# Reordering the weight setup of a decoder layer: q and k centred ahead of x's transposes, v and the small weights behind k's first quarter

### What does this kernel compute?

```python
x = x + attn(layernorm(x))             # 16 heads of 64, rotary q and k, causal softmax, W_qkv and W_out
x = x + cross_attn(layernorm(x), ctx)  # 16 heads of 8, biases, no mask
x = x + ffn(layernorm(x))              # sign(weights) matmul, times scale, plus bias, clipped to +-100
```

### What does the change do?

Only the setup and the first two steps of each list differ; the loop's body is the same. It does six things:

1. SyncE loads the identity and q's weights first, then both tiles of x, then the rotary tables, k's weights, the five small loads, v's weights.
2. VectorE makes `centre` ahead of everything.
3. TensorE turns the rotary tables and centres q and k ahead of step -1, and so ahead of both transposes of x.
4. ScalarE rounds q's and k's weights ahead of all copies of x's transposes (behind `xn` of tile 1).
5. TensorE centres v behind K0, waits until VectorE has split v (a new semaphore `v_split`), centres the two small weights, and goes on with Q1. VectorE splits v and copies the small weights behind its first four rotary products (`q_cos`, `q_sin`, `k_sin`, `k_cos`) instead of ahead of the statistics of tile 2.
6. A wait of VectorE that its own order already covers goes.

```diff
             sp.dma_start(ident[:], ident_in).then_inc(ident_loaded, 16)
             sp.dma_start(w_raw[0], w_q).then_inc(w_in[0], 16)
+            for par in range(2):
+                sp.dma_start(x_in[par][:], x[par * P:(par + 1) * P, :]).then_inc(x_loaded[par], 16)
             for table in range(2):
...
-            sp.dma_start(x_in[1][:], x[P:2 * P, :]).then_inc(x_loaded[1], 16)
+            sp.dma_start(w_raw[1], w_k).then_inc(w_in[1], 16)
             for dst, src in small_loads:
                 sp.dma_start(dst, src).then_inc(small_in, 16)
-            sp.dma_start(w_raw[1], w_k).then_inc(w_in[1], 16)
...
                     projection_t(k0_psum, 1, 0).then_inc(t_k0, 2)
+                    if not b1.exists(2):
+                        pe.wait_ge(rope_ready, 1)
+                        centred(2)
+                        pe.wait_ge(fw_ready, 1)
+                        pe.wait_ge(v_split, 1)
+                        mm(REST[:, 0:D], centre[:], cwq_raw[:], start=True, stop=True)
+                        mm(REST[:, D:2 * D], centre[:], fw_raw[:], start=True, stop=True).then_inc(rest_centred, 1)
...
                     transpose(x_psum_a[:, 0:P], xn[0][a0.par][:], ident[:]).then_inc(t_xT, 1)
-                    if not a0.exists(2):
...
+            pe.wait_ge(rope_loaded, 4 * 16)
+            for table in range(2):
...
+            last.then_inc(rope_turned, 1)
+            pe.wait_ge(centre_ready, 1)
+            for of in SPLIT_ORDER[0:2]:
+                centred(of)
             run(pe, step, 6)
...
                     nc.scalar.activation(xn[0][b1.par][:], x_in[b1.par][:], ACT.Identity, scale=rstd_x[:, b1.par:b1.par + 1]).then_inc(a_xn[0], 1)
+                    if not b1.exists(2):
+                        for i, of in enumerate(SPLIT_ORDER[0:2]):
+                            act.wait_ge(w_centred, i + 1)
+                            copy(w_hi[of][:], SPLIT_SLOT[of][:]).then_inc(w_high, 1)
...
                         nc.vector.tensor_copy(rope_s[:], SPLIT_SLOT[2][:, SEQ:2 * SEQ]).then_inc(rope_ready, 1)
+                        for i, of in enumerate(SPLIT_ORDER[0:2]):
+                            dve.wait_ge(w_high, i + 1)
+                            tt(w_lo[of][:], SPLIT_SLOT[of][:], w_hi[of][:].bitcast(F32), ALU.subtract).then_inc(w_split, 1)
...
                     times(k_cos[0], k0_psum, rope_c).then_inc(d_k0, 2)
+                    if not b2.exists(2):
+                        dve.wait_ge(w_high, 3)
+                        tt(w_lo[2][:], SPLIT_SLOT[2][:], w_hi[2][:].bitcast(F32), ALU.subtract).then_inc(v_split, 1)
+                        dve.wait_ge(rest_centred, 1)
+                        nc.vector.tensor_copy(cwq[:], REST[:, 0:D])
+                        nc.vector.tensor_copy(fw[:], REST[:, D:2 * D]).then_inc(rest_split, 1)
...
+            dve.wait_ge(ident_loaded, 16)
+            ts(centre[:], ident[:], 1.0, 1.0 / D, ALU.mult, ALU.subtract).then_inc(centre_ready, 1)
             run(dve, step, 6)
```

More of the change, by code:

```diff
@@ L151, in decoder_layer @@
         SWAPS = 4 * 16
-        act_setup, pool_setup, centre_ready, w_centred, w_high, w_split = map(
-            sem, ["act_setup", "pool_setup", "centre_ready", "w_centred", "w_high", "w_split"])
+        act_setup, pool_setup, centre_ready, w_centred, w_high, w_split, v_split = map(
+            sem, ["act_setup", "pool_setup", "centre_ready", "w_centred", "w_high", "w_split", "v_split"])
         fw_doubled, fw_ready, rest_centred, rest_split, rope_turned, rope_ready = map(
@@ L253, in decoder_layer @@
         REST = slot[1][:, BANK:2 * BANK]
-        FIRST_IN = [(w_split, 1), (w_split, 3), (w_split, 2), (ident_loaded, 16), (ident_loaded, 16)]
+        FIRST_IN = [(w_split, 1), (rest_split, 1), (w_split, 2), (ident_loaded, 16), (ident_loaded, 16)]
         def read_out(held, me, s):
@@ L298, in _ @@
         def _(sp):
-            sp.dma_start(x_in[0][:], x[0:P, :]).then_inc(x_loaded[0], 16)
             sp.dma_start(ident[:], ident_in).then_inc(ident_loaded, 16)
             sp.dma_start(w_raw[0], w_q).then_inc(w_in[0], 16)
+            for par in range(2):
+                sp.dma_start(x_in[par][:], x[par * P:(par + 1) * P, :]).then_inc(x_loaded[par], 16)
             for table in range(2):
@@ L506, in step @@
                     if not a2.exists(2):
-                        pe.wait_ge(w_split, 3)
+                        pe.wait_ge(v_split, 1)
                     projection(v_psum_a, a2).then_inc(t_v, 1)
@@ L706, in step, with centred @@
                     transposes(probs_t_psum_a, probs[a2.par]).then_inc(t_pT, 1)
+            def centred(of):
+                pe.wait_ge(w_in[of], 16)
+                for to, cols in zip(halves(SPLIT_SLOT[of]), halves(w_raw[of])):
+                    last = mm(to, centre[:], cols, start=True, stop=True)
+                last.then_inc(w_centred, 1)
+            pe.wait_ge(rope_loaded, 4 * 16)
+            for table in range(2):
+                last = transpose(SPLIT_SLOT[2][:, table * SEQ:(table + 1) * SEQ],
+                                 rope_raw[:, table, :, :].rearrange("p a d -> p (a d)"), ident[0:SEQ, 0:SEQ])
+            last.then_inc(rope_turned, 1)
+            pe.wait_ge(centre_ready, 1)
+            for of in SPLIT_ORDER[0:2]:
+                centred(of)
             run(pe, step, 6)
@@ L757, in step @@
                     copy(xnT_hi[:, own(a1)], x_psum_a[:, 0:P]).then_inc(a_xT, 1)
[L758 to L761, removed]
                 if b5.exists():
@@ L918, in step @@
                     nc.vector.bn_aggr(mv_x[:, a1.par, :], stats[0][a1.par][:]).then_inc(d_mv[0], 1)
-                    if not a1.exists(2):
-                        dve.wait_ge(ident_loaded, 16)
-                        ts(centre[:], ident[:], 1.0, 1.0 / D, ALU.mult, ALU.subtract).then_inc(centre_ready, 1)
                 if b1.exists():
@@ L935, in step @@
                         nc.vector.scalar_tensor_tensor(fw_raw[:], fw_raw[:], 1.0, fscale[:], ALU.subtract, ALU.mult).then_inc(fw_ready, 1)
[L936 to L942, removed]
                 if a4.exists():
@@ L1001, in step @@
                     dve.wait_ge(x_loaded[a0.par], a0.landed)
-                    if not a0.looped:
-                        if a0.exists(2):
-                            dve.wait_ge(d_mv[0], a0.n - 1)
                     nc.vector.bn_stats(stats[0][a0.par][:], x_in[a0.par][:]).then_inc(d_stats[0], 1)
```

### What does the profiler show before the change?

The page is one execution under the profiler, slowest core; times in us unless marked ns, Lnnn a source line. Parts: engine busy times, 40 slices in busy tenths (PEclk is TensorE's granted clock), DMA queues, the critical chain, the costliest instruction groups (busy, mean ns, idle before and its releaser), DMA issues.

```text
span 958.2 us, 44881 instructions
## 1 busy us (share of the span) xinstructions
PE 912.8 (95%) x18386; PEld 812.6 (85%) x18386; DVE 845.3 (88%) x1291; ACT 646.4 (67%) x1350; POOL 808.1 (84%) x1032
## 2 busy tenths in 40 slices
PE   4699999999999999999999999999999999999885
PEld 2588888988998899889889998998899899889763
DVE  2779999999999999999999999999999999999752
ACT  2146776777677677767767776677777767767763
POOL 1567888989988998999898999988999999898845
PEclk9899999999999999999999999999999999999997
DMA  4544444433444433334443333444433344443100
GB/s 127 129 104 107 118 118 97 110 94 88 105 119 116 115 95 93 90 94 120 117 119 96 94 95 88 115 118 118 106 95 95 88 104 120 115 112 96 44 12 15
DMA packets 81810, 95.83 MB, mean 100 GB/s; under 512 B 14560, under 2 KB 64864, under 8 KB 81760
## 3 DMA queue, kind: packets, MB, share of 16 engines
q1 hardware_dynamic: 81760, 95.12, 40.9%
HBM read 15.37 MB, written 4.19 MB: 20 GB/s over the span
## 4 chain that ended last, share of the span: by engine, by line
PE 91%; ACT 2%; DVE 1%; SPq 1%; POOL 1%; DMA 1%; issue 1%; POOLq 0%; DVEq 0%; ACTq 0%
PE bank L450 12%; PE slot L475 11%; PE slot L443 7%; PE slot L458 6%; PE slot L405 6%; PE slot L407 6%; PE slot L406 6%; PE slot L434 6%; PE slot L468 5%; PE slot L413 3%; PE slot L414 3%; PE slot L415 3%; PE slot L422 2%; PE bank L573 1%; PE bank L501 1%; PE bank L608 1%
## 5 line engine op out<-in xcount | busy, mean ns | idle before, releaser
L405 PE MATMUL slot<-xnT_split,w_hi 128*128 128x256 f32 x512 | 156.6, 306 | 9.7 <-POOL xnT_split L1150 4.5
L407 PE MATMUL slot<-xnT_split,w_lo 128*128 128x256 f32 x512 | 145.8, 285 | 0.0
L406 PE MATMUL slot<-xnT_split,w_hi 128*128 128x256 f32 x512 | 145.6, 284 | 0.0
L450 PE MATMUL bank<-wo,oT 128*128 128x128 f32 x1024 | 124.7, 275 | 2.4 <-ACT oT L861 1.6
L450 PEld LDWEIGHTS bank<-wo,oT 128*128 128x128 f32 x1024 | 121.9, 192 | 5.6 <-issue 2.9
L405 PEld LDWEIGHTS slot<-xnT_split,w_hi 128*128 128x128 f32 x512 | 98.4, 192 | 11.5 <-ACT v L798 3.7
L406 PEld LDWEIGHTS slot<-xnT_split,w_hi 128*128 128x128 f32 x512 | 99.1, 193 | 0.1
L407 PEld LDWEIGHTS slot<-xnT_split,w_lo 128*128 128x128 f32 x512 | 97.8, 191 | 0.0
L443 PEld LDWEIGHTS slot<-pT,v 64*64 64x64 f32 x4096 | 66.9, 134 | 26.3 <-issue 26.3
L877 DVE TENSOR_TENSOR q_cos<-slot,rope_c 128x1024 f32<-128x1024 f32 x64 | 77.4, 1210 | 2.1 <-PE slot L407 1.5
L877 DVE TENSOR_TENSOR k_cos<-slot,rope_c 128x1024 f32<-128x1024 f32 x64 | 77.5, 1211 | 1.7 <-issue 1.7
(11 more groups left out here) (168 smaller groups left out, 2857.3 us busy)
## 6 DMA issues: line engine op xcount, KB each, us to landing
q_swap<-q_sin SPq DMA_DIRECT2D x256, 128.0 KB, 2.3
k_swap<-k_sin SPq DMA_DIRECT2D x256, 128.0 KB, 2.3
xv<-xnT_split SPq DMA_DIRECT2D x64, 128.0 KB, 2.3
x_in<-in_x SPq DMA_DIRECT2D x64, 64.0 KB, 1.8
x_res<-in_x SPq DMA_DIRECT2D x64, 64.0 KB, 1.8
ctxT<-in_ctx_t SPq DMA_DIRECT2D x64, 64.0 KB, 1.9
out_y<-y SPq DMA_DIRECT2D x64, 64.0 KB, 1.6
probs<-in_w_q SPq DMA_DIRECT2D x1, 512.0 KB, 3.7
```

The costliest lines, as they stand in the source:

```text
L405: mm(cols, hi, xnT_hi, start=True, stop=False)
L406: mm(cols, hi, xnT_lo, start=False, stop=False)
L407: last = mm(cols, lo, xnT_hi, start=False, stop=True)
L450: last = mm(psum[:, 0:D], oT[t.par][:, pair, :], wo[:, pair, :], start=pair == 0, stop=pair == PAIRS - 1)
```

### How fast was the old version?

| | us |
|---|---|
| median of 3 runs | 960.38 |
| lowest, highest | 959.58, 963.26 |
| the profiled execution | 960.01 |
| its span | 958.2 |
| TensorE busy in the span | 912.8 |
| VectorE busy | 845.3 |
| GpSimd busy | 808.1 |
| ScalarE busy | 646.4 |

### What was predicted before the run?

The loop was taken as bound by TensorE, the setup's price as the start of tile 2's scaling: 25.57 to 22.1, 3.5 us earlier, other edits nothing. So 960.38 - 3.5 = 956.9 us, range 953.3 to 961.0.

### What happened to the run time?

Change in run time: -0.41%.

The changed kernel takes 956.27 us in the median of 20 runs (954.53 to 960.81), the kernel before 960.02 in 20 (958.69 to 963.32): a ratio of 0.9959, with an interval of 0.9948 to 0.9970, or 3.75 us less. The forecast was 956.9, 3.5 less, within 953.3 to 961.0. Run again beside later experiments it took 957.05 against 959.44, a ratio of 0.9974 (0.9962 to 0.9985), or 2.4 us less. The gain is clear of no change; its size differs by 1.4 us between the two.

The account below looks back on a forecast made before the run.

Parts of the forecast that it names:

- main step: Setup, ScalarE: tile 2's scaling starts at 22.1 instead of 25.57, 3.5 us earlier, and SyncE's row of issues with it.
- The terms up to Q0: Setup: rotary tables' transposes at 6.7, k's rounding at 13.4, Q0 at 15.85 instead of 22.13.
- the forecast 13.4: Setup, ScalarE: rounding of k's centred weights, 6.66 us behind the tables' transposes as before, 2.8 earlier.
- I assume the same rise: Centring on TensorE: the clock rises from 1.2 to 2.4 GHz as before; without it k costs 0.96 us more.
- rival C: Setup: TensorE stays at the low clock up to v's centring; 4.9 lost against 3.5 gained, 961.8 us; chance 0.13.
- its three terms: Low clock in the setup: k costs 0.96 us more, Q0 and K0 2.2, v's centring 1.7.
- I cost this wait at nothing: Setup, TensorE: waiting for VectorE's split of v ahead of the small weights and Q1 adds no time.
- 1.6 us in hand: Slack of the wait for v's split: `q_sin` ends at 27.3, SyncE asks for it at 28.9.
- Rival B: Setup: the wait for v's split sets the shift through Q1, 2.3 us or less, 958.1 us; chance 0.14.
- That shift then reaches the end one for one: Behind the setup: TensorE bounds the unchanged loop, so moving its beginning moves the end by the same amount.

Follow-up runs that it names:

- scaling first: The changed kernel with ScalarE scaling tile 2 ahead of rounding v instead of behind it; 956.60 us, ratio 0.9963 to the kernel before.
- scaling late: The changed kernel with four copies of 0.9 us each on ScalarE ahead of tile 2's scaling; 960.92 us, ratio 1.0006 to the kernel before.
- split late: The changed kernel with three more products of 1.13 us each on VectorE ahead of v's split; 959.84 us, ratio 0.9986 to the kernel before.
- both moves: The changed kernel with tile 2's scaling ahead of v's rounding, and Q1 and K1 ahead of the small weights; 955.56 us, ratio 0.9952.
- lean fillings: The changed kernel with two unread 512-column matmuls in each of four TensorE waits, 32 added instructions; 957.30 us, ratio 0.9974 to the kernel before.
- the five: The changed kernel with unread 256-column matmuls filling five TensorE waits, 96 added instructions; 958.81 us, ratio 0.9977 to the kernel before.
- both moves and lean fillings: The both moves kernel with two unread 512-column matmuls in each of three TensorE waits, 24 added instructions; 955.86 us, ratio 0.9957.

### Why the prediction held, and where it did not

The mechanism was right in its main step: the gain is the shift of tile 2's scaling, carried by SyncE's row to the next pair's Q0. Delaying that scaling cost the whole gain; moving Q0 by 4.5 us, with 1.8 of the scaling, won nothing that the time shows; and with v back in its place the scaling's 3.06 stood almost unchanged to the last tile. The terms up to Q0 were within 0.1 us, and the size, 3.5, lies between the measured 3.75 and 2.4.

Some of that is luck. In the twelve profiles with this centring k's rounding came anywhere from 12.24 to 13.77, by when the clock rose; that the first met the forecast 13.4 could not be known. And in both profiles of the changed kernel tile 2's scaling gained 2.1 and 2.3, not 3.5.

Three steps missed.

"I assume the same rise" of the clock held for the centring, but the clock did not stay. In both profiles of the changed kernel Q0 and K0 ran low. That is rival C in part: of its three terms only Q0 and K0 was paid, 1.4 of its 2.2. C as a whole, slower than before, did not come. Ahead of Q0 TensorE stood for 2.26 us in six profiles: in four of them the granted clock was 0.50 from there or within half a microsecond (the changed kernel twice, scaling first, scaling late), in two it stayed at 1.00 (split late, both moves). It went on at 1.00 behind 2.20 as well, ahead of v put back in its place. The wait alone doesn't decide. The Trainium skill's "TensorE: Matmul & The Clock Gate", section "HAM oscillation — how this bites in real kernels", quoted with rival C, tells of bursts that each start at the low clock behind a wait; four of these six profiles agree with it and two do not.

"I cost this wait at nothing" held in both profiles of the changed kernel, where SyncE's row set the next Q0; what was mis-sized is the margin, 1.6 us in hand. I measured the wait for v's split against SyncE's request for `q_sin`, and forgot the path by V of tile 0 and ScalarE's copy of v to the next Q0. With the lean fillings, where the clock was high, V began at 28.20, took 1.6 and its copy 1.0, so Q0 could have started near 31.0 by this path and did at 31.80: 0.8 in hand. Moving the scaling alone gave 1.6 of 4.6 at the next Q0 for this reason. Rival B was thus close, not far.

"That shift then reaches the end one for one" holds in the loop, as the table shows, and with v back also in the fill (3.07 at tile 1, 2.97 at tile 5); it does not hold in every fill. With the scaling alone moved, 4.1 of 5.5 us were lost between tiles 2 and 5. The two low stretches there last 3.4 us each, and at half clock can explain 1.7 each, 3.4 together, at most. With the five and the lean fillings, which have no low stretch there, 0.8 and 1.4 were lost between the same tiles; with both moves and lean fillings, which have one of 7 us, 4.8. So the clock goes with the greater part of the loss; that it causes it, and what the rest is, stays open.

How the median comes to 3.75 is only partly shown. The first profiled execution of the changed kernel, at 958.12, gained 1.9 on the profiled 960.01 of before; the second, at 957.18, gained 2.8, of which 1.0 stood at tile 64 and 1.8 came behind it, where the drain's low stretches lie. Both had Q0 and K0 at the low clock. Runs in which they are high should have the missing 1.4, and the run with v's split delayed shows that this happens: its scaling came at 20.80, 2.7 earlier than in the first profile, 1.2 of it by the earlier rise in the centring. No profile of the unaltered kernel with a high clock there was taken, and the one profile of the kernel before doesn't tell how far its own setup varies.

### What carries over to other kernels?

In a pipeline's fill ask not what starts the first matmul, but which late step the in-order queues tie the next round to; here it was one 0.4 us activation behind a rounding in ScalarE's list. Before calling a new wait free, follow every path to the next shared event; where two lie close together, shortening one wins little more than the margin of the other (here 1.6 of 4.6 us at the next Q0), and both have to be moved (4.6). A shift seen at one point of the fill is not yet a gain: compare one recurring instruction across the whole trace.

### What was not expected of the hardware?

Matmuls that only fill waits held TensorE at the full clock to the end of the loop, but with 96 added instructions stalls of 1.1 to 1.4 us, put down to issue, stood in the drain some 850 us later; with 32, one of 1.79 at 188 us. The same 2.26 us of standing, behind the same work, was followed by either level of the clock. The clock's low stretches moved from kernel to kernel: 16 to 19, 26 to 29 and 40 to 49 us in both profiles of the changed one, 53 to 57 and 77 to 81 beside others with one more step moved.
